# Far values by rows from DRAM scratch, and a value sum normalised after the band, in a windowed-attention kernel

**Trace summary.** One profiled execution on the slowest core, in us unless ns is written; L12 is line 12 of the kernel. 1 busy time (PEld: TensorE's weight loads), 2 busy tenths in 40 slices (PEclk: granted clock), 3 DMA queues, 4 the chain that ended last, 5 costly groups with the idle time before them and its releaser, 6 DMA issues.

```text
span 466.4 us, 12959 instructions
## 1 busy us (share of the span) xinstructions
PE 435.1 (93%) x4682; PEld 293.2 (63%) x4682; DVE 416.3 (89%) x986; ACT 320.2 (69%) x646; POOL 360.4 (77%) x410
## 2 busy tenths in 40 slices
PE   8696889999999999999999999999999998989575
PEld 5343465766757585766757585766757584847364
DVE  2586799999999999999999999999999999998643
ACT  3555468777777778687777777687777776764634
POOL 7593969797887979696987879696987879696421
PEclk9798999999999999999999999999999999999989
DMA  6001809072453627082553627081544526080900
GB/s 252 16 18 38 167 28 176 3 176 47 121 101 87 136 65 157 3 183 40 129 91 89 136 67 155 2 191 31 139 83 94 113 72 134 36 171 2 200 15 23
DMA packets 54223, 44.14 MB, mean 95 GB/s; under 512 B 27248, under 2 KB 41488, under 8 KB 54032
## 3 DMA queue, kind: packets, MB, share of 16 engines
q1 hardware_dynamic: 54160, 43.31, 42.4%
HBM read 24.45 MB, written 18.85 MB: 93 GB/s over the span
## 4 chain that ended last, share of the span: by engine, by line
PE 77%; DVE 7%; DMA 2%; issue 2%; ACT 1%; POOL 1%; SPq 0%; ACTq 0%; POOLq 0%; DVEq 0%
PE bank L384 20%; PE bank L471 8%; PE bank L369 7%; PE bank L494 6%; PE bank L440 6%; PE bank L343 5%; PE bank L344 5%; PE bank L427 4%; PE bank L392 4%; PE bank L419 2%; PE bank L448 2%; PE bank L463 2%; DVE prod L868 1%; DMA band_scratch<-attn 1%; DMA v<-v_scratch 1%
## 5 line engine op out<-in xcount | busy, mean ns | idle before, releaser
L1194 POOL TENSOR_TENSOR prod<-q,k 128x1496 f32<-128x1496 f32 x48 | 144.0, 3015 | 17.2 <-ACT k L650 17.2
L868 DVE SCALAR_TENSOR_TENSOR prod<-bank,par,k 128x1496 f32<-128x1496 f32 x80 | 140.7, 1764 | 3.3 <-ACT k L650 3.3
L384 PE MATMUL bank<-prod,ew 128*32 128x374 f32 x1024 | 84.0, 479 | 0.4 <-POOL prod L1194 0.4
L1179 POOL TENSOR_TENSOR fprod<-q,k 128x374 f32<-128x374 f32 (+6 forms) x112 | 80.3, 748 | 0.0
L1218 POOL TENSOR_TENSOR acc<-acc,tmp 128x310 f32<-128x310 f32 (+4 forms) x80 | 53.6, 671 | 30.2 <-DVE tmp L933 25.4
L384 PEld LDWEIGHTS bank<-prod,ew 128*32 128x32 f32 x1024 | 31.5, 109 | 45.6 <-issue 40.5
L369 PE MATMUL bank<-xn,par 128*128 128x374 f32 x128 | 52.0, 511 | 4.5 <-ACT vtok L676 2.6
L584 ACT ACT_TABLE_LOAD x38 | 48.8, 1283 | 1.4 <-PEq L1322 0.7
L471 PE MATMUL bank<-x,par 128*128 128x374 f32 x128 | 46.8, 487 | 2.8 <-ACT x L716 2.5
L494 PEld LDWEIGHTS bank<-par,hid 128*128 128x128 f32 x384 | 46.2, 192 | 3.2
L494 PE MATMUL bank<-par,hid 128*128 128x128 f32 x384 | 47.7, 275 | 0.0
(11 more groups left out here) (128 smaller groups left out, 890.4 us busy)
## 6 DMA issues: line engine op xcount, KB each, us to landing
band_scratch<-attn SPq DMA_DIRECT2D x16, 769.5 KB, 5.8
band<-band_scratch SPq DMA_DIRECT2D x64, 192.0 KB, 4.0
v<-v_scratch SPq DMA_DIRECT2D x32, 192.0 KB, 5.5
v_scratch<-vtok SPq DMA_DIRECT2D x16, 192.0 KB, 5.7
xT<-x_dram SPq DMA_DIRECT2D x16, 187.5 KB, 5.8
out_dram<-osb SPq DMA_DIRECT2D x16, 128.0 KB
par<-params_dram SPq DMA_DIRECT2D x1, 1688.0 KB, 7.1
out_dram<-osb SPq DMA_DIRECT2D x16, 59.0 KB
```

Source lines behind the costliest of these rows:

```text
L384: done = mm(home(f"s{c}")[32 * g:32 * g + 32, lo:N], ew[:, c * CW + j, :], src[:, j, lo:N], start=first or only, stop=last or only)
L868: v.scalar_tensor_tensor(bass.AP(prod[c][:, :, :].tensor, part * N, [[CW * N, 128], [PARTS * N, w], [1, N]]), home("q")[:, 0:N].unsqueeze( ...
L1179: last = g.tensor_tensor(fprod[:, i, o:N], q[q_.s][:, o:N], k[q_.s][:, KPAD:KPAD + N - o], ALU.mult)
L1194: g.tensor_tensor(bass.AP(prod[c][:, :, :].tensor, part * N, [[CW * N, 128], [PARTS * N, w], [1, N]]), q[q_.s][:, :].unsqueeze(1).broadcas ...
```

**Timings so far.**

- median of three runs: 471.86 us
- the profiled execution's own time: 468.25 us
- its span in the trace: 466.4 us
- mean granted TensorE clock: 0.983
- TensorE busy: 435.1 us (93%)
- VectorE busy: 416.3 us (89%)
- GpSimd busy: 360.4 us (77%)
- ScalarE busy: 320.2 us (69%)
- DMA moved: 44.14 MB in 54223 packets

**Task.**

```python
z, f, o = tanh(conv(W_z)), sigmoid(conv(W_f)), sigmoid(conv(W_o))   # c = f*c + (1-f)*z ; h = o*c
OFFSETS = [0..32, 48, 64, 96, 128, 192, 256]         # the longer ones never reach a valid token here
q, k, v = split(layernorm(h) @ W_qkv + b_qkv)        # 8 heads of 16
scores[o, n] = q[n] . (k[n - o] * (1 + scale_embed[o])) / 4 + bias[o, head]    # n - o < 0: masked
attn = softmax(scores over o)
out[n] = sum_o attn[o, n] * v[n - o] * if_gain[head]
h += (out * sigmoid(x @ W_gate + b_gate)) @ W_out + b_out
h += ffn(layernorm(h))                               # w1, gelu, w2; top-2 gates, capacity 128 per expert
```

**Change tried.**

- The value projection gives rows of tokens at once (three matmuls, tokens as output rows), with the value bias added only at the gate; the separate copy and turn of the values go.
- Value rows are written to a scratch with 64 zero rows ahead. Four more reads bring them back shifted by 48, 64 and 96 rows, and by 192 (as 64 behind the tile). Offsets 128 and 256 use whole earlier tiles and need no read.
- The far weights stay rows of tokens: VectorE multiplies the three near ones in one instruction, GpSimd the three far ones in one each, and GpSimd sums them in rows.
- The band holds exponentials that are not normalised, written by ScalarE straight into the tile that is stored. The sum over band and far values is multiplied by the reciprocal, and then turned to channels (`turn_o`). The softmax's exponentials are computed a second time, for the sum and for three of the far weights.
- In the band product the weights and the values change sides, so that tokens are the output rows.
- Each engine's order, the banks and the order of the heads are new, the offsets of the last chunk are ordered 128, 48, 192, 64, 256, 96, and there is one turn more (BATCH + 6).

```diff
-FAR_ORDER = [96, 48, 128, 64, 192, 256]
+FAR_ORDER = [128, 48, 192, 64, 256, 96]
+NEAR = 3
+FPAD = FAR[NEAR - 1]
+FROM = [o // 128 for o in FAR]
...
+            def read_near(q_):
+                sp.wait_ge(vtok_out[q_.s], 16 * (q_.g + 1))
+                after(sp, near_ready, q_.b - 1)
+                for i in range(NEAR):
+                    back = bass.AP(v_dram.tensor, (q_.s * (FPAD + NP) + FPAD - FAR[i]) * D, [[D, 128], [128 * D, TT], [1, D]])
+                    sp.dma_start(vnear[q_.s][:, i, :, :], back).then_inc(vnear_in[q_.s], 16)
...
+            def value_project(q_, *before, head=False):
...
+                for t in range(TT):
+                    done = mm(home("v")[:, t * D:(t + 1) * D], xn[q_.s][:, t * 128:(t + 1) * 128], P("qkv", 2 * D, 3 * D),
+                              start=True, stop=True)
...
-            def turn_values(q_, *before):
-            def far_weights(q_, *before):
-            def spread_far(q_, i, *before, head=False):
...
-                        done = mm(home("pv")[32 * i:32 * i + 32, n:n + BT], pair,
-                                  bandT[t % 2][:, i * 128 + u * BT:i * 128 + (u + 1) * BT], start=True, stop=True)
+                        done = mm(home("pv")[BT * u:BT * (u + 1), t * D + i:(t + 1) * D:PAIRS],
+                                  bandT[t % 2][:, i * 128 + u * BT:i * 128 + (u + 1) * BT], pair, start=True, stop=True)
+            def turn_o(q_, *before):
+                for t in range(TT):
+                    done = tr(home("ot")[:, t * 128:(t + 1) * 128], onorm[:, t, :], ident)
...
-            def copy_v(q_):
-            def far_copy(q_):
+            def open_gate(q_):
+                A(gate[q_.s][:, :], gate[q_.s][:, :], ACT.Identity, bias=onec[:, 0:1]).then_inc(open_ready, 1)
+            def softmax_dense(q_):
+                for e in range(2):
+                    done = A(pairs[:, :, e, :, 0:DENSE], rows[:, :, e, :, 0:DENSE], ACT.Exp)
+            def softmax_far(q_):
+                A(home("ts2")[:, 0:rows * NEAR].rearrange("p (o r) -> p r o", o=NEAR), sc[:, :, DENSE + 1:NO:2], ACT.Exp)\
+                    .then_inc(wfar_ready, 1)
...
-            def far_attention(q_):
-            def softmax_out(q_):
-            def far_value(q_, i):
+            def near_values(q_):
+                v.tensor_tensor(bass.AP(near[:, :, :, :].tensor, 0, [[NEAR * TT * D, 128], [WIN, rows], [PAIRS, HD], [1, PAIRS]]),
+                                weight.unsqueeze(2).broadcast_to([128, rows, HD, PAIRS]),
...
+            def attention_norm(q_):
+                v.tensor_tensor(bass.AP(onorm[:, :, :].tensor, 0, [[TT * D, 128]] + split),
+                                bass.AP(home("pv")[:, :].tensor, 0, [[512, 128]] + split),
+                                each.broadcast_to([128, TT * 2, HD, PAIRS]), ALU.mult).then_inc(onorm_ready, 1)
...
-            def split_far(q_):
+            def far_values(q_, i):
+                g.tensor_tensor(far[i - NEAR][:, :, :].rearrange(split, e=2, i=PAIRS),
+                                weight.unsqueeze(2).broadcast_to([128, rows, HD, PAIRS]),
+                                src.rearrange(split, e=2, i=PAIRS), ALU.mult).then_inc(far_ready[i], 1)
             def far_sum(q_, i):
-                g.tensor_tensor(acc[:, o:N], acc[:, o:N], tmp[i % 2][:, o:N], ALU.add).then_inc(acc_added[i], 1)
+                g.tensor_tensor(near[:, 0, t0:TT, :], near[:, 0, t0:TT, :], term, ALU.add).then_inc(acc_added[i], 1)
```

More of the change, by code:

```diff
@@ L102, in build @@
         xrow, xrow2 = (sb(n, [128, TT, D]) for n in ("xrow", "xrow2"))
-        xn = [sb(f"xn{s}", [128, N]) for s in range(2)]
+        xn = [sb(f"xn{s}", [128, NP]) for s in range(2)]
         q = [sb(f"q{s}", [128, N]) for s in range(2)]
         k = [sb(f"k{s}", [128, KPAD + NP]) for s in range(2)]
-        vT = [sb(f"vT{s}", [128, LOCAL + NP]) for s in range(2)]
         gate = [sb(f"gate{s}", [128, N]) for s in range(2)]
@@ L115, in build @@
         sm = sb("sm", [128, TT * HEADS])
+        rs = [sb(f"rs{s}", [128, TT * HEADS]) for s in range(2)]
         attn = [sb(f"attn{s}", [128, TT, AW]) for s in range(2)]
-        attnf = sb("attnf", [128, TT * 2, FH])
-        rest = sb("rest", [128, TT * 2, FH])
-        far3 = sb("far3", [128, TT * 2, 3, FH], bf16)
         band = sb("band", [128, TT, BW])
         bandT = [sb(f"bandT{i}", [128, BW]) for i in range(2)]
-        vtok = sb("vtok", [128, TT, 2, WIN])
-        v2 = [sb(f"v2{s}", [128, NBLK, 2, WIN]) for s in range(2)]
[L124 to L128, removed]
+        vtok = [sb(f"vtok{s}", [128, TT, D]) for s in range(2)]
+        vnear = [sb(f"vnear{s}", [128, NEAR, TT, D]) for s in range(2)]
+        vfar = [sb(f"vfar{s}", [128, TT - 1, D]) for s in range(2)]
+        near = sb("near", [128, NEAR, TT, D])
+        far = [sb(f"far{i}", [128, TT - FROM[i], D]) for i in range(NEAR, NFAR)]
+        v2 = [sb(f"v2{s}", [128, NBLK, 2, WIN]) for s in range(2)]
+        onorm = sb("onorm", [128, TT, D])
         ao = sb("ao", [128, NP])
@@ L183, in build @@
         sm_ready, rs_ready = sem("sm_ready"), sem("rs_ready")
[L184 to L188, removed]
+        attn_ready, wfar_ready = sem("attn_ready"), sem("wfar_ready")
+        near_ready, vtok_ready = sem("near_ready"), sem("vtok_ready")
+        far_ready = {i: sem(f"far{i}_ready") for i in range(NEAR, NFAR)}
         acc_added = {i: sem(f"acc{i}_added") for i in range(1, NFAR)}
-        vtok_mm, vtok_ready = sem("vtok_mm"), sem("vtok_ready")
         bandT_mm = [sem(f"bandT{t}_mm") for t in range(TT)]
@@ L317, in turn @@
                     load_x(a0)
+                if a4:
+                    write_attn(a4)
+                    read_band(a4)
+                    read_far(a4)
                 if a3:
-                    write_attn(a3)
                     write_values(a3)
-                if a5:
-                    store_out(a5)
-            pipeline(sp, turn, range(BATCH + 5))
+                    read_near(a3)
+                if a6:
+                    store_out(a6)
+            pipeline(sp, turn, range(BATCH + 6))
             sp.wait_ge(out_stored[0], 32 * BATCH // 2)
@@ new lines, in turn @@
+                if a5:
+                    attend(a5, 1)
+                    attend(a5, 2)
+                if a6:
+                    up(a6, 1, ("tb2", a5), ("ts1", a4), ("f", a1), ("g", a4), ("up1", a7))
+                if a1:
+                    convolve(a1, 2, ("tb1", a5), ("xb", a3), ("pos", a7), ("o", a2))
+                if a6:
+                    up(a6, 2, ("v", a3), ("k", a3), ("dn", a7))
+                if a5:
+                    turn_o(a5, ("pv", a5))
+                if a3:
+                    project(a3, "g", ("up1", a6), ("tb2", a5), ("ts1", a4), ("f", a1))
@@ new lines, in turn @@
+                if a6:
+                    up(a6, 0, ("ts2", a4), ("s0", a4), ("z", a1), ("up0", a7))
+                    up(a6, 3, ("lg", a6))
+                if a5:
+                    out_project(a5, ("ot", a5))
+                if a0:
+                    convolve(a0, 0, ("up0", a6), ("ts2", a4), ("s0", a4), ("z", a1), head=True)
+                if a6:
+                    positions(a6, ("o", a1), ("tb1", a5), ("xb", a3), ("pos", a7))
+                    down(a6, 1, ("up2", a6), head=True)
@@ new lines, in turn @@
+                if a0:
+                    convolve(a0, 1, ("g", a3), ("up1", a6), ("tb2", a5), ("ts1", a4), ("f", a1))
+                if a2:
+                    turn_h(a2, ("ht", a3))
+                if a6:
+                    down(a6, 2)
+                    down(a6, 0)
+                if a3:
+                    score(a3, 1, 3, ("up3", a6), ("lg", a6), ("x2b", a6), ("s1", a4), first=True)
+                    score(a3, 1, 0)
+                    score(a3, 1, 2)
+                    score(a3, 0, 3, ("z", a0), ("up0", a6), first=True)
+                    score(a3, 1, 1, last=True)
+                    score(a3, 0, 0)
+                    score(a3, 0, 1)
+                    score(a3, 2, 0, ("op", a5), ("ot", a5), ("pv", a5), ("tb0", a5), ("s2", a4), first=True)
+                    score(a3, 0, 2, last=True)
+                    score(a3, 2, 1, last=True)
@@ L504, in turn @@
+                if a2:
+                    turn_x(a2, ("pos", a6), ("o", a1))
+                if a5:
+                    turn_x2(a5, ("s1", a3), ("up3", a6))
+                if a3:
+                    turn_scores(a3, 0, ("q", a3))
+                    turn_scores(a3, 1, ("f", a0), ("g", a3))
+                    turn_scores(a3, 2, ("s0", a3))
+                if a5:
+                    logits(a5, ("x2b", a5), head=True)
                 if a4:
-                    far_weights(a4, ("ts2", a4))
@@ L569, in turn @@
-                if a0:
-                    convolve(a0, 0, ("v", a2), ("vt", a3), ("tb2", a4), ("ts1", a3), ("z", a1), head=True)
-            pipeline(pe, turn, range(BATCH + 5))
+                    turn_band(a4, 2, ("ts1", a3), ("f", a0), ("g", a3), ("up1", a6))
```

(152 more changed lines are left out.)

404 lines of the change are left out of this document (122 added, 282 removed).

**Effect.** New time over old: 0.9463, so faster.

The kernel after takes 445.79 us (median of four, 445.01 to 447.94), the kernel before 471.68 us (four, 467.96 to 473.86): ratio 0.9463, 95% interval 0.9424 to 0.9502, 26 us less. The profiled execution took 446.38 us, its span is 444.6 us. The profiled execution of the kernel before (468.25 us, span 466.4) was 3.4 us faster than its median, so the two spans differ by only 21.8 us.

A forecast was written before the change was run, and what follows sets the result against it. The prediction took TensorE to bound the kernel, with VectorE close behind. From 472 us it took 29 us (sixteen times 1.8 us of TensorE) and added 9 us for one more pipeline turn: 452 us, range 439 to 470.

The forecast's parts named there:

- TensorE bounds the steady turns: Steady part: TensorE busy for all 28.00 us of a 28 us stretch, VectorE close behind at 27.52 us; one sequence takes some 25.8 us.
- 1.8 us less of TensorE per sequence: TensorE, per sequence: spreading far weights 1.3 us and turning them 0.5 us go; values' turn returns, value projection taken as even.
- Sixteen times that is 29 us: Whole kernel: the net 1.8 us saved on TensorE, taken sixteen times, gives 29 us less.
- VectorE falls by 2 us and only keeps out of the way: VectorE, per sequence: loses about 4.1 us, gains about 1.4 and 0.55 us; 2 us less, so it doesn't block TensorE's 1.8 us.
- One more pipeline turn costs 9 us: Fill and drain: some 53 us for five such turns before, so one more turn adds about 9 us.
- GpSimd trades the split for products of similar size and stays below both: GpSimd, at 23.5 us of a 28 us stretch: row products of similar size replace the split; it stays below TensorE and VectorE.
- The way to slower: New order, longer hand-overs: TensorE waits 2.5 us more per sequence, 40 us, giving 492 us; chance of slower 0.15.

**Why the prediction came out where it did.**

The kernel went from 471.7 to 445.8 us, ratio 0.9463 (0.9424 to 0.9502); 452 us was predicted, range 439 to 470. The way and the first limit, TensorE, were right. That the total came so near was luck: several terms of the sum were mis-sized and cancelled each other. The sum had 29 us less for TensorE, 9 us more for one more turn, and nothing for VectorE. The runs show about 11 us less for TensorE, about 10 us less for VectorE, no clear price of the turn, and some 5 us for what is left.

The main cause is the work taken off the two fullest engines, in an order that lets the relief through. The change takes 0.83 us of TensorE's work and 1.4 us of VectorE's from each sequence. With 0.85 us of TensorE's work put back into the kernel after, it took 457.2 us (11.4 more). With one VectorE addition of 1.32 us per sequence put back, 455.6 us (9.8 more); VectorE's busy time then rose by 16.5 us, where the change had taken 24.8. With both put back, 466.2 us (20.4 more), though the VectorE additions of that run read two operands from SBUF and GpSimd's busy time rose by 15.5 us with them. By the medians 5.5 us are left to the new order and whatever else changed, by the spans of the profiled executions 2.2 us.

In what follows a full turn is the time from one sequence's block of score matmuls to the next one's in the steady part.

- "TensorE bounds the steady turns." Right, for the kernel after too: 0.85 us of added matmuls lengthened its full turn from 25.22 to 26.07 us. In the kernel before a full turn was 26.11 us, not the 25.8 us that the prediction read, and VectorE worked 25.6 us of it.
- "1.8 us less of TensorE per sequence." This is the step that was furthest off: 0.83 us. The matmuls that spread the far weights were taken as 1.3 us from their busy time, which overlaps with that of their neighbours; as pieces of the chain of waits they took 0.73 us. The value projection was taken as even, but went from 0.63 to 0.87 us, as three matmuls instead of one. The Trainium skill, Perfetto Trace Analysis, "Identifying the Most-Contended Engine", says that the busy share of matmuls is no good measure of how near TensorE is to its limit. The trace agrees: 24.00 of 24 us busy at a turn of 26.11 us and at one of 25.22 us.
- "Sixteen times that is 29 us." Sixteen times 0.83 us would be 13.3 us, and TensorE's work put back cost 11.4 us. So of the 17.6 us by which the term was too large, some 15 come from the size per sequence, and only 2 from the factor. Nine of the full turns gave 7.9 us together; in the first and last turns TensorE is not always the one that ends the turn.
- "VectorE falls by 2 us and only keeps out of the way." It fell by 1.4 us per turn, and the sum's zero for it was the second large error: putting work back on VectorE cost 9.8 us. By the spans 3.0 us of it lie in nine full turns and 7.3 us in the first and last turns.
- "One more pipeline turn costs 9 us." Nothing so large can be seen. The first score matmuls start 31.7 us after the kernel's start, where it was 28.1; from the last sequence's score matmuls to the end it takes 51.1 us, where it was 50.5. No run takes the added turn away alone, so its own cost stays open.
- "GpSimd trades the split for products of similar size and stays below both." Its busy time rose by 13.1 us. In the full turns it stays below, at 21.2 of 24 us. In the last turns the chain is GpSimd's, with turns of 23 us, so it now holds what is left there.
- The way to slower, longer hand-overs that make TensorE wait, did not come: TensorE reads as busy without a gap in the full turns.

What the sum could not know is that the same savings are nearly worthless in the old order. There, with TensorE's far matmuls cut to 8 columns and two of the values' three transposes left out, the kernel took 469.7 us (0.9966, 0.9928 to 1.0004); without the far matmuls at all, 469.5 us (0.9944, 0.9899 to 0.9989); with the far products of VectorE cut, 472.2 us (0.9999, 0.9955 to 1.0043); with the matmuls and the products cut to 8 columns, 469.3 us (0.9966, 0.9926 to 1.0005). Without the far matmuls the full turn fell only to 25.7 us, as they had filled short waits: 0.15 us came back ahead of the band's turn, 0.14 ahead of another, 0.15 in the second FFN layer. So neither the removed work nor the new order alone is the gain: the work was worth about 20 us in an order laid out without it, and 2 to 3 us in the old one. In the old order's last turns the chain ran through VectorE's softmax sum, statistics and score product and not through the far products, which is one reason why cutting these gave nothing there. Why nothing came through in its first turns stays open; which of the many changes of order lets the relief through was not tried one by one.

**What to carry to other kernels.**

Size a removed matmul by its piece of the chain of waits and not by its busy time. For the first and last turns ask which other engine ends them: relief of that engine counts too, though it is not the first limit of the steady part. Where a second engine is within 2% of the first, put a price on its relief; here the two prices about added up (11.4 and 9.8 us alone, 20.4 us together). Don't expect a saving before the order has been laid out anew: filler that hides a hand-over gives back waits when it goes. When you put work back as a test, use operands from the same memories as the work that was removed, and check by the busy times how much was put back.

**What the runs showed of the hardware.**

A VectorE addition with two SBUF operands and GpSimd's instructions hold each other up. Put into the kernel after, the 936-element one took 1166 to 4278 ns, median 1972; another of 192 elements took 745 ns on the mean, and 350 ns in the two cases where no GpSimd instruction ran beside it. GpSimd's mean for one group of adds rose from 641 to 833 ns. With one operand in PSUM, 1122 elements took 1316 ns and GpSimd lost nothing (373.2 us busy, and 373.5 without). The Trainium skill, SBUF — State Buffer, "SBUF: two separate sides", has it that VectorE with two SBUF inputs and a GpSimd instruction that reads SBUF take one port pair in turns, each for a whole instruction; the traces agree. What it cost depended on the place in the order: with 0.85 us more of TensorE the same additions met GpSimd otherwise (1318 ns for the long one, and another group of GpSimd's adds up from 1011 to 1318 ns), and the kernel was 4.5 us faster than without, 466.2 and 470.7 us.
